# New static engine orders for an eight-core graph and attention layer, planned with another load rate

## What was changed

The entries of `RANKS` and the whole of `BUMPS` are replaced with other numbers, and two modelled durations of the planner change: a MiB of load is taken to last 3.25 us where it was 3.5 (`MB`), and the load of the second part of the weights with the masks 0.95 of a MiB where it was 0.75. The computation, the tiles, the buffers, the order of the load list (`LOADS`), `WARM` and the instructions of each task are the same. Orders on the engines, the banks of PSUM that a task gets, and the number and places of the fillers come out of the plan anew.

```diff
 RANKS = {
-    "warm": (43.46, 60.3, -113.64, 83.44), "key_ones": (586.94, 284.34, 148.09, 453.74), "masks": (105.86, 1, 1, 1),
...
-    "keys": (4641.8, 50.98, 89.6, 254.32), "queries": (-911.32, -170.7, -465.19, -516.23),
...
-    "store": (-625.76, 113.2, 40.56, -132.27), "turn_over": (4130.35, 224.34, -54.33, 231.85),
...
+    "warm": (10.32, 135.06, 119, 318.2), "key_ones": (-98.88, -88.96, -165.25, 183.76), "masks": (141.46, 1, 1, 1),
...
+    "keys": (277.19, -77.54, 212.19, 485.39), "queries": (253.3, -482.68, 298.89, -209.04),
...
+    "store": (-625.76, 19.52, 40.56, 442.74), "turn_over": (2578.71, 224.34, -54.33, 231.85),
...
 }
 REACH = {"PE": 0.06, "ACT": 0.0, "DVE": 0.0, "POOL": 0.26}
 BUMPS = {
...
-    ("scores", 15): 5641.9, ("scores", 30): 156.3, ("scores", 31): 147.6, ("exp", 46): -10.1, ("scores", 68): 0.3,
...
+    ("scores", 15): 6184.1, ("exp", 16): -125.9, ("scores", 44): -122.7, ("scores", 52): 148.0, ("exp", 57): 81.5,
...
 }
@@ -268,7 +269,7 @@
     return RANKS[kind][group_of(name)] + BUMPS.get(name, 0.0)
 
 
-MB = 3.5
+MB = 3.25
 LOADED = ("x", "gnn_w", "rest_w", "block", "strip")
 
 
@@ -284,7 +285,7 @@
     for g in range(NG):
         add(("x", g), "SP", 0.25 * MB, [("x", g - 1)] if g else [], rank=0.5 + 0.01 * X_BEFORE[g] - 0.002)
     add(("gnn_w",), "SP", 0.3 * MB, [("x", 1)], rank=0.525)
-    add(("rest_w",), "SP", 0.75 * MB, [("acc", 0, 2)], rank=0.6)
+    add(("rest_w",), "SP", 0.95 * MB, [("acc", 0, 2)], rank=0.6)
     for n, (g, first) in enumerate(LOADS):
         after = [("block", n - 1)] if n else [("x", 0)]
         if n >= BLOCK_RING:
```

More of the change, by code:

```diff
@@ L193 @@
-    "edge_sum": (-140.75, -239.03, 211.62, 162.03), "nbr": (64.93, -34.13, -72.31, -309.77),
-    "base": (-124.32, -113.42, -747.44, 366.19), "edge_w": (-218.96, 52.06, -224.75, -82.29),
[4 rows of a table removed]
-    "features": (153.05, -206.22, -176.21, -665), "sxT": (-548.38, -357.04, 34.07, 193.19),
-    "keys": (4641.8, 50.98, 89.6, 254.32), "queries": (-911.32, -170.7, -465.19, -516.23),
-    "hi_k": (-118.79, 134.83, 100.39, -26), "lo_k": (79.74, 28.99, 80.82, 95.39),
-    "hi_q": (27.88, -625.06, 501.63, 87.05), "lo_q": (33.35, 4.83, -42.4, -202.04),
@@ L203 @@
[L203 to L214, removed]
@@ L215 @@
-    "mix_turn": (116.16, 130.13, 230.98, 93.91), "gate_shift": (-212.37, 86.19, -216.52, 45.15),
-    "gate_exp": (-26.91, -26.57, -288.56, -88.44), "shared": (-125.98, 402.98, -39.84, -130.94),
[3 rows of a table removed]
-    "fxT": (139.98, 16.14, 6.59, 18.73), "nonzero": (169.28, -198.45, -284.99, -404.77),
[4 rows of a table removed]
-    "out_exp": (-167.35, -236.52, -71.46, -258.18), "result": (153.21, -404.06, -39.92, -262.16),
-    "store": (-625.76, 113.2, 40.56, -132.27), "turn_over": (4130.35, 224.34, -54.33, 231.85),
-    "resid": (-90.59, -149.07, -40.01, 881.29), "fc_m": (-82.19, -145.25, -144.36, -177.97),
@@ new lines @@
+    "stats1": (145.45, 302.62, 50.46, -216.12), "rstd": (317.41, -546.89, 1.51, 252.76),
+    "refine": (215.64, 227.29, 138.85, -199.3), "xn": (175.43, 93.51, -137.92, -17),
+    "xn_b": (514.02, -245.74, 138.32, 159.22), "bias": (-218.25, -331.05, 357.88, -141.72),
+    "turn": (121.35, 135.8, -242.6, 78.37), "xnT": (863.51, -169.23, 112.36, 198.08),
+    "zero": (-24.59, -552.67, 296.8, 185.33), "cols": (-72.94, -126.14, -24.44, -393.24),
+    "edge_sum": (-15.25, -92.2, 692.85, -30.54), "nbr": (1196.43, -28.94, 12.16, -463.29),
@@ new lines @@
+    "base": (-426.65, 301.35, -62.44, 36.69), "edge_w": (-294.99, 260.13, -92.45, -191.57),
[4 rows of a table added]
+    "features": (-124.49, 116.97, 256.94, 441.29), "sxT": (263.71, -9.15, 345.54, 59.42),
+    "keys": (277.19, -77.54, 212.19, 485.39), "queries": (253.3, -482.68, 298.89, -209.04),
+    "hi_k": (216.11, 168.26, -65.06, 869.14), "lo_k": (-64.17, -125.81, -96.16, 80.36),
+    "hi_q": (64.07, -408.78, -166.06, -211.12), "lo_q": (263.44, -27.53, 1133.64, 148.66),
+    "values": (68.17, 254.59, 743.78, 595.8), "v": (-87.35, 112.75, 715.87, 288.52),
@@ new lines @@
+    "own": (-583.09, 298.68, 0.75, 173.43), "own_back": (-84.69, 1125, 128.55, -12.83),
+    "acc": (-275.31, 74.78, 851.32, 598.46), "edge": (27.54, 73.25, 263.02, -75.72),
+    "col_sum": (-314.16, 424.74, -405.87, 164.66), "chunk": (-260.28, -175.03, 192.77, -77.87),
+    "cmax": (-134.04, 55.46, 424.59, 82.68), "row_max": (102.56, 874.49, 21.97, -51.99),
+    "turn_max": (-178.01, 237.31, 682.95, -505.58), "max_rows": (78.32, -85.58, -152.77, 76.71),
+    "scores": (150.87, 637.09, -690.94, -655.75), "exp": (823.25, 62.05, -96.65, -154.28),
@@ new lines @@
+    "pv": (56.99, -427.11, 339.06, -427.71), "add_pair": (184.04, 2.03, -98.4, -29.39),
+    "add_quad": (-11.58, 114.94, -290.15, 32.56), "pair_v": (-494.18, -52.25, -241.1, 428.89),
+    "quad_v": (286.45, 322.72, -9.28, 91.79), "sums": (1.42, 96.04, 155.98, -129.53),
+    "row_sums": (501.18, 163, -31.5, -295.3), "early": (44.42, 147.28, 151.58, -426.25),
+    "sum_turn": (-37.39, 130.88, -12.53, 6.43), "logits": (-9.34, 116.51, 35.02, 351.7),
+    "mix_turn": (116.16, 118.84, 230.98, 271.32), "gate_shift": (-212.37, 509.7, -216.52, 675.85),
@@ new lines @@
+    "gate_exp": (-26.91, -156.59, -288.56, -650.38), "shared": (-125.98, 212.56, -39.84, -248.7),
[3 rows of a table added]
+    "fxT": (139.98, -142.89, 6.59, 118.28), "nonzero": (169.28, -306.44, -284.99, 66.01),
[4 rows of a table added]
+    "out_exp": (-167.35, 102.97, -71.46, -507.84), "result": (153.21, -1.35, -39.92, 169.32),
+    "store": (-625.76, 19.52, 40.56, 442.74), "turn_over": (2578.71, 224.34, -54.33, 231.85),
+    "resid": (-90.59, -141.87, -40.01, 164.37), "fc_m": (-82.19, 314.02, -144.36, -376.52),
+    "back_x": (159.45, 11.56, -97.04, 101.52), "back_y": (285.99, -175.23, -19.36, 84.49),
@@ L234 @@
+    "back_g": (-136.49, -441.19, 162.24, 481.69), "sum2": (544.01, -149.76, 141.9, -124.18),
+    "refine2": (-247.98, 40.4, 394.05, -43.58), "out_max": (-4.35, -708.47, -75.37, -187.25),
+    "kept": (456.56, 359.22, 328.02, 127.39), "weigh": (-79.69, -149.08, 104.73, 60.7),
+    "centre_g": (-194, 109.98, -165.03, 163.44), "gate_g": (-369.41, -43.57, 147.68, -97.91),
+    "gate_c": (-220.82, 218.53, -87.2, 223.08), "gate_cg": (-57.75, -202.64, 393.28, -60.62),
 }
@@ L236 @@
 BUMPS = {
[L237 to L242, removed]
-    ("scores", 15): 5641.9, ("scores", 30): 156.3, ("scores", 31): 147.6, ("exp", 46): -10.1, ("scores", 68): 0.3,
-    ("exp", 78): -90.7, ("add_pair", 0): -36.0, ("pv", 12): 239.3, ("back_g", 0): 15.6, ("rstd2", 1): 8.8,
+    ("warm", 6): 106.5, ("cols", 0): 225.2, ("edge_w", 0): -29.6, ("refine", 1): -112.1, ("cols", 2): -145.5,
+    ("group", 2): 142.5, ("lo_q", 2, 2): 34.4, ("sxT", 3): 5.2, ("lo_k", 3, 0): -51.8, ("lo_q", 3, 0): 17.3,
+    ("lo_k", 3, 1): 49.7, ("own", 3): 54.9, ("acc", 0, 6): 68.8, ("edge", 0, 1): -366.1, ("edge", 0, 3): 34.5,
+    ("edge", 3, 15): 17.3, ("turn_max", 0, 1): 130.2, ("max_rows", 0, 1): -65.1, ("chunk", 8): -148.3,
+    ("turn_max", 1, 0): 49.5, ("chunk", 42): 51.3, ("cmax", 46): 3.7, ("cmax", 49): -48.4, ("cmax", 54): 19.5,
+    ("cmax", 61): 118.7, ("chunk", 62): 191.2, ("chunk", 78): 46.8, ("exp", 10): -24.8, ("exp", 13): -51.0,
+    ("scores", 15): 6184.1, ("exp", 16): -125.9, ("scores", 44): -122.7, ("scores", 52): 148.0, ("exp", 57): 81.5,
+    ("exp", 72): 1.3, ("exp", 77): -35.0, ("pv", 9): 19.1, ("pv", 18): -41.9, ("add_quad", 4): 166.4,
+    ("kept", 1): -22.5,
 }
```

## The computation

```python
def _L0_gnn_ref(node_features, edge_features, adj, weight, bias):
    neighbor_node_features = adj @ node_features
    neighbor_edge_features = jnp.einsum('ij,ji->i', adj, edge_features)[:, None]
    support = jnp.concatenate((node_features, neighbor_node_features, neighbor_edge_features), axis=1)
    return support @ weight + bias

def _L0_ffn_ref(x, ...):
    sx = jnp.einsum('bsh,ndh->bnsd', x, hl_w) + hl_b[None, :, None, :]
    q = jnp.einsum('bnsd,neod->bneso', sx, wq)
    k = jnp.einsum('bnsd,nod->bnso', sx, wk)
    v = jnp.einsum('bnsd,nod->bnso', sx, wv)
    scores = jnp.einsum('bnesd,bntd->bnest', q, k) * d ** 0.5 + causal
    att = jax.nn.softmax(scores, axis=-1)
    qkv = jnp.einsum('bnest,bntd->bnesd', att, v)
    ...  # gate over the 4 experts, residual, layer norm, two 32x32 layers, layer norm, output gate

x = x + _L0_gnn_ref(_layernorm(x, axis=-1), adj, adj, L0_gnn_weight, L0_gnn_bias)
x = x + _L0_ffn_ref(_layernorm(x, axis=-1)[None], ...)[0]
```

## Where the time went without the edit

| what | value |
|---|---|
| median of 3 runs | 217.23 us (216.92 to 217.39) |
| profiled execution | 217.76 us, span of the slowest core 216.0 us |
| spans of the eight cores | 212.4 to 216.0 us |
| mean granted TensorE clock, by core | 0.984 to 0.997 |
| TensorE busy | 202.2 us of 216.0 (94%) |
| VectorE, ScalarE, GpSimd busy | 154.5, 111.8, 41.6 us |
| read from HBM | 28.19 MB |

### One profiled run, no edit

One profiled execution on the slowest core, in us unless ns is written; L12 is line 12 of the kernel. 1 busy time (PEld: TensorE's weight loads), 2 busy tenths in 40 slices (PEclk: granted clock), 3 DMA queues, 4 the chain that ended last, 5 costly groups with the idle time before them and its releaser, 6 DMA issues.

```text
span 216.0 us, 4045 instructions; the slowest of 8 cores (212.4 to 216.0 us)
## 1 busy us (share of the span) xinstructions
PE 202.2 (94%) x1355; PEld 118.8 (55%) x1355; DVE 154.5 (72%) x441; ACT 111.8 (52%) x235; POOL 41.6 (19%) x41
## 2 busy tenths in 40 slices
PE   5899899989999999999999999999999999999970
PEld 2344344544436545576554686757577776676440
DVE  2369974465767883579877888798768786996734
ACT  8931121251791437943159846699474779442111
POOL 3005330010000000200000306651497830000000
PEclk9999999999999999999999999999699999999996
DMA  5999999999999926994000000000000000000000
GB/s 112 275 311 313 321 344 321 289 310 327 325 333 326 324 92 155 299 306 160 3 0 2 0 6 15 5 0 0 3 0 3 2 3 0 3 3 15 0 0 12
DMA packets 10564, 28.72 MB, mean 133 GB/s; under 512 B 1200, under 2 KB 2096, under 8 KB 10544
## 3 DMA queue, kind: packets, MB, share of 16 engines
q1 hardware_dynamic: 10544, 28.46, 42.0%
HBM read 28.19 MB, written 0.26 MB: 132 GB/s over the span
## 4 chain that ended last, share of the span: by engine, by line
PE 67%; SPq 12%; DMA 9%; DVE 6%; ACT 3%; issue 2%; DVEq 0%; ACTq 0%
PE bank_A L1342 18%; DMA blocks<-adj_turned 9%; SPq L836 6%; PE bank_O L1455 5%; PE bank_S L1421 4%; SPq L826 4%; PE bank_A L1442 3%; PE bank_E L1442 3%; PE bank_O L1471 3%; PE bank_E L1356 2%; PE bank_S L1442 2%; PE bank_A L1421 2%; PE bank_M L1421 2%; DVE probs L803 2%; PE bank_M L1455 1%
## 5 line engine op out<-in xcount | busy, mean ns | idle before, releaser
L1342 PE MATMUL bank_A<-blocks,xn 128*128 128x512 f32 x128 | 61.5, 602 | 2.4 <-DMA blocks<-adj_turned 1.7
L1342 PEld LDWEIGHTS bank_A<-blocks,xn 128*128 128x128 f32 x128 | 22.6, 189 | 24.8 <-issue 20.2
L803 POOL TENSOR_TENSOR probs<-probs 128x768 f32<-128x768 f32 (+3 forms) x12 | 18.5, 1549 | 86.4 <-PE bank_O L1455 85.9
L994 DVE TENSOR_REDUCE chunk_max<-bank_S 128x1 f32<-128x512 f32 (+1 forms) x39 | 24.4, 625 | 9.6 <-PE bank_S L1421 9.3
L1421 PE MATMUL bank_S<-keys,queries 96*128 96x512 f32 (+1 forms) x39 | 19.0, 486 | 0.0
L945 DVE CUSTOM_DVE_ANT_0 strips<-strips,blocks 128x512 f32<-128x512 f32 (+3 forms) x24 | 14.3, 605 | 3.8 <-DMA strips<-adj_rows 3.1
L803 POOL TENSOR_TENSOR blocks<-blocks 128x1024 f32<-128x1024 f32 x6 | 14.2, 2379 | 9.4 <-PE bank_O L1455 8.8
L1310 PE MATMUL bank_S<-ident_bf 128*128 128x512 bf16 x48 | 13.5, 426 | 2.2 <-POOL ident_bf L865 2.2
L1225 ACT ACTIVATE keys<-bank_S 32x512 fp32r<-32x512 f32 x24 | 14.1, 589 | 1.5 <-PE bank_S L1393 1.1
L945 DVE CUSTOM_DVE_ANT_0 probs<-probs,blocks 128x512 f32<-128x512 f32 (+3 forms) x16 | 11.1, 708 | 5.2 <-DMA probs<-adj_rows 5.1
L994 DVE TENSOR_REDUCE chunk_max<-bank_A 128x1 f32<-128x512 f32 (+1 forms) x20 | 12.4, 631 | 2.5 <-PE bank_A L1421 2.4
(11 more groups left out here) (291 smaller groups left out, 416.8 us busy)
## 6 DMA issues: line engine op xcount, KB each, us to landing
blocks<-adj_turned SPq DMA_DIRECT2D x32, 512.0 KB, 14.2
strips<-adj_rows SPq DMA_DIRECT2D x12, 256.0 KB, 14.2
probs<-adj_rows SPq DMA_DIRECT2D x12, 256.0 KB, 14.8
strips<-adj_diagonal SPq DMA_DIRECT2D x3, 640.0 KB, 9.9
x<-x_tokens SPq DMA_DIRECT2D x4, 256.0 KB, 10.5
pack<-weights SPq DMA_DIRECT2D x1, 837.5 KB, 18.8
probs<-adj_diagonal SPq DMA_DIRECT2D x1, 640.0 KB, 16.1
pack<-weights SPq DMA_DIRECT2D x1, 320.0 KB, 11.9
```

The lines of the kernel that those rows point to most:

```text
L803: last = engine.tensor_tensor(total, total, prob_view(other, strip, many), ALU.add)
L994: dve.reduce_max(chunk_max[:, g, 2 * h + half, c:c + 1], bank_of("chunk", i)[:, 0:cols], AX).then_inc(s["cmax"], 1)
L1342: last = pe.matmul(bank[:], xn[:, first + j, :], blocks[:, n % BLOCK_RING, j, :], start=i == 0 and j == 0, stop=i == BLOCKS - 1 and j == B ...
```

## Forecast, written ahead of the run

Loads were taken to bound the start, gapless TensorE work the middle, and a chain of small steps the end. From 217.2 us, 1.0 us came off for fillers and 0.3 us was added: 216.5 us, between 214.6 and 218.6.

## Measured

Change in run time: +2.8%.

The changed kernel takes 222.68 us (median of 4 runs, 222.03 to 223.38) where the kernel before takes 217.12 us: a ratio of 1.0277, interval 1.0235 to 1.0320. The profiled execution took 222.03 us, with a span of 220.2 us on core 4. The spans of the other cores are 215.2 to 219.4 us: the spread between cores was 3.6 us (212.4 to 216.0) and is now 5.0 us. Timed again on another occasion, the change gave 220.94 us (median of 4 runs) against 215.83 us, a ratio of 1.0241 (1.0203 to 1.0280). One of those four runs was a slow one, with one die behind the other at a lower clock; the other three have a median of 220.55 us. The ratios are given with a 95% interval and differ by up to 0.3% from the quotient of the medians beside them (1.0256 for the first measurement).

The account below looks back on a forecast made before the run.

Parts of the forecast that it names:

- A slowdown: Whole kernel: the outcome of being slower than the kernel before by over 0.2%, given a chance of 0.33.
- the sum: Whole kernel: 217.2 us before, less 1.0 us for fillers, plus 0.3 us for lost slack, giving 216.5 us.
- nothing for the middle: From 48 to 199 us: TensorE busy nearly without a gap, so another order gives at most 1 us; counted as nothing.
- The other side: 151 us of gapless work: `exp`, probability sums or a row maximum just too late, waits of 0.5 us each, 218.7 us.
- The gain of 1 us from the load rate: Between 20 and 40 us: better foreseen loads let ready work replace a few of 20 fillers, 1 us of 5.01.
- 0.3 us of lost slack: No place given: 0.3 us added to the time for work that the old slack hid.

## Afterwards

### Why the prediction was wrong

It said 216.5 us, 0.3% faster, in a range of 214.6 to 218.6 us; the time is 222.68 us, 2.8% slower (ratio 1.0277, 1.0235 to 1.0320). A slowdown had a chance of 0.33, but its size lies 4.1 us above the range.

**The main cause.** The new order of VectorE puts the four products (`edge`) of the last diagonal strip of `adj` between chunk maxima 9 and 13, where the strip has not landed: it lands at 91.4 to 94.1 us by core, and VectorE waits from 89 us on. Behind it stands the maximum that frees TensorE's next bank of PSUM, and TensorE stands for up to 3.4 us near 92 us. On every core that wait is VectorE's wait for the strip less 1.85 us, the time that VectorE had in hand (5.04 and 3.19 us on the slowest core). With the four products and their sum moved back behind maxima 19 to 23 and nothing else, the changed kernel measures 1.0003 of the kernel before (0.9977 to 1.0030); with the early place put into the kernel before, that becomes 1.0317 of itself (1.0273 to 1.0360).

**Why the strip is late.** A store of 32 KB to HBM is issued at 68 us behind the loads, and its read-back, next but one in SyncE's order, waits for it until 79 us. Then four blocks go out right in front of the strip. The change's plan, as the kernel's program works it out, takes the store as landed at 71.2 us and the strip at 89.1 us, and puts the first product right behind it; on the chip the strip is 2.3 to 5.0 us later than that. With the read-back moved behind the last load, the strip's first product starts at 87.2 to 89.6 us, the wait is all but gone and the ratio is 1.0023 (0.9993 to 1.0053). So the loss needs both: an order that asks for the strip early, and a queue that is held.

**Where the sum failed: nothing for the middle.** The sum put the stretch from 48 to 199 us at nothing, since TensorE was busy there nearly without a gap and another order could gain 1 us at most. This read the busy 20.00 of 20 us as a property of the work. It is a property of the order: the same matmuls in another order had 16.50 us busy between 80 and 100 us on the slowest core. A stretch without gaps bounds the gain of a new order and says nothing of its loss.

**The other side was named and mis-sized.** The prediction's counter-case was a row maximum laid just too late for TensorE, in waits of 0.5 us each as for the blocks, 218.7 us in all. The kind was right, but neither the late strip nor the hold of the queue was in it. Its size came from waits for blocks, which were 0.6 us at most; here one load is behind a held queue, so a single wait is 3.2 us on the slowest core, and the clock falls behind it. Windows of 92 to 100 us in the changed kernel, core 4 and then core 1, whose wait was 1.0 us:

```profile
92.00:100.00 8.00, 4.50 (x12) 2.28 (x10) 5.08 (x17) 1.09 (x2) 0.00 (x0) 0.68 0.62 234
```

```profile
92.00:100.00 8.00, 6.46 (x31) 3.98 (x31) 7.81 (x29) 1.73 (x5) 0.00 (x0) 1.00 0.35 123
```

A mean granted clock of 0.68 over 8 us is 8 x 0.32 = 2.6 us of full-rate time, a little of it inside the wait, and the 0.55 from 100 to 102 us is another 0.9 us. Beside it stand 3.5 us without matmuls, where core 1 has 1.5 us. An estimate from these rows: core 4 lost 2.0 us more to waits than core 1, and some 3.2 us to the clock. Core 1, which kept its clock, has a span of 215.2 us, core 4 one of 220.2 us, which fits; the slowest core sets the time. The Trainium skill, "TensorE: Matmul & The Clock Gate", section "What's actually happening", has the engine at 1.2 GHz after idling and at 2.4 GHz when busy; the trace agrees, with the half clock (a granted clock of 0.50) on cores 0, 3, 4 and 7 behind the wait and the full clock again later. The length of the wait alone doesn't decide it: core 7 fell to the half clock behind waits of 1.16 and 0.59 us, and core 6 kept the full clock behind 1.76 and 0.59 us. Ten filler matmuls put into the wait gave a ratio of 1.0134 (1.0074 to 1.0194) against 1.0241 (1.0203 to 1.0280) without them. The two were timed on different chips and VectorE waited less for the strip on most cores of the first, so the share of the clock in the whole loss isn't settled.

**The gain of 1 us from the load rate did not come.** The sum took 1 us for fillers between 20 and 40 us that ready work would replace, less 0.3 us of lost slack. The rate was read rightly, 3.23 us for a MiB, and fillers did go. Line 1311 alone (warm and filler matmuls), changed kernel, core 4, where the kernel before has 8.21 us (24 matmuls) and 5.01 us (20) on core 5:

```profile
0.00:20.00 20.00, 4.35 (x11) 1.57 (x11) 0.91 0.88 256
20.00:40.00 20.00, 4.55 (x18) 1.67 (x18) 1.00 1.01 324
```

That is 29 matmuls for 44, and 4.3 us less. But the wait for blocks rose from 1.7 to 3.5 us, and on three of the eight cores the granted clock fell to between 0.83 and 0.92 over the first 20 us, where all cores of the kernel before had 1.00. The 24th of the 32 adjacency blocks is multiplied by 91.4 to 92.0 us on the eight cores, for 90.7 to 93.1 us before, so up to there little or nothing is won. With the two durations changed alone, under the old ranks, the fillers fell as well (27 for 44, core 2) and the 24th block came at 87.3 to 89.4 us, on another chip, and still the ratio is 1.0014 (0.9984 to 1.0044). So fewer fillers at the start did not shorten the kernel in either order; why the earlier middle of that run didn't carry to the end is not shown.

**What stays open.** Between 140 and 160 us the new orders leave TensorE busy 18.36 us, for 19.80 before, 0.8 us of it a wait for ScalarE's `exp`. The kernel with the edge products moved back has the same gap (63.2 of 65 us busy from 100 to 165 us, for 63.4 in the change and 64.8 before) and is as fast as before, so the gap doesn't make the new orders slower than the old; it may use up a gain that they have elsewhere. Whether closing it would make them faster was not tried.

### What to carry to other kernels

In a static order, look at each instruction that waits for a load and ask what stands behind it on its engine: a late load costs nothing where the engine's next work is not wanted, and where it is, all of its lateness beyond the time in hand, and the clock. A plan that is made tighter should first have every hold of the load queue in it at its measured length, above all a read-back that waits for a store: here the plan had the store landed 7.5 to 8.3 us too soon, and put a product right behind a strip that came 2.3 to 5.0 us later than planned. And a gapless stretch says only that a new order can't gain there.

### What the runs showed that was not expected

The time that a small store takes to be seen goes with what is in the queue ahead of it. DMA issues on core 1 of the changed kernel (KB each, us from issue to landing), first from 68 to 80 us, behind four strips of 256 KB and two blocks of 512 KB that were issued from 59.9 to 64.3 us and took 14 to 15 us to land, then from 120 to 132 us, with next to no loads in flight:

```profile
own_rows<-x SPq DMA_DIRECT2D x1, 32.0 KB, 10.7
```

```profile
own_rows<-x SPq DMA_DIRECT2D x1, 32.0 KB, 1.6
```

The block that is issued right behind the first store is not what delays it: in the kernel before, nothing is issued behind the store until its read-back, and the read-back still goes out 9.0 to 10.0 us later on the eight cores. The planner gives a store 2.3 us, which is near the second row. The Trainium skill, "DMA: Bandwidth & Descriptors", section "Queues, rings and completion order", says that an engine takes descriptors in ring order and that the semaphore's increment lands only after all earlier writes of that DMA engine; the two rows above agree with that, 10.7 us behind loads and 1.6 us with none.
